# First attention stages put in another order, key sums as a column beside the values, and another order in VectorE's attention loop

### Which function is being tuned?

```
x: (16, 250, 128) float32, LOUT = 123
h = tok(x)                      # per batch and feature: window of 128 steps, weights tau**k, times 1 / sum of tau**k
h = h + attn0(layernorm(h))     # below
h = h + ffn0(layernorm(h))      # 8 experts, each takes its top tokens
h = h + attn1(layernorm(h))     # 8 heads, softmax over 123 tokens, own token masked
h = h + ffn1(layernorm(h))      # 8 experts, top 1

def attn0(x):                   # linear attention, 8 heads of 16
    q, k, v = x @ wq.T + bq, x @ wk.T + bk, x @ wv.T + bv
    q, k = elu(conv3(q)) + 1, elu(conv3(k)) + 1      # causal depthwise convolution of 3 taps
    v = conv3(v)
    KV = einsum("bhsd,bhse->bhde", k, v)
    Z = 1 / einsum("bhsd,bhd->bhs", q, k.sum(axis=2) + 1e-6)
    a = einsum("bhde,bhsd,bhs->bhse", KV, q, Z) @ wo.T + bo
    x = ln(x + a)
    return ln(x + mlp(x))
```

### What does the change do?

In the first stages VectorE makes the weights times taps, their low parts and the key and value bias, which GpSimd made before. The sum of taps for the bias comes from three products on TensorE with diagonal matrices. Groups 1 to 3 of the first normalisation go from VectorE to ScalarE, and the lists of TensorE, ScalarE and VectorE are put in another order. The squares for the sum of powers stand between the scans of the first group. A column of ones stands beside the values of each batch (`kvt` has 257 columns a batch instead of 256), so that one product gives values and key sum; its result is evacuated two batches at a time instead of four. In the attention loop VectorE's weight copies, reciprocals, residual and statistics are in another order, and TensorE issues the second scores ahead of its wait for the last queries and keys.

```diff
...
@@ -422,25 +424,38 @@
                 group_to_features(g, z, norm_[0], ps[6 + g % 2], z_tr[0])
 
             def y_across(g):
-                group_to_tokens(g, yT, filt_y, ps[(0, 1, 2, 5)[g]], y_tr)
+                if g == 3:
+                    pe.wait_ge(zlo_ev, 2)
+                group_to_tokens(g, yT, filt_y, ps[Y_BANK[g]], y_tr)
 
             y_across(0)
+            pe.wait_ge(diag_s, 2)
+            pe.wait_ge(wc_in, 16)
+            for j, t in enumerate((kv_diag[0], kv_diag[1], ident[0:L, 0:L])):
+                last = mm(ps[4][0:L, 0:2 * D], t, wc[0:L, j * 3 * D + D:(j + 1) * 3 * D], start=j == 0, stop=j == 2)
+            last.then_inc(tapsum_mm, 1)
             y_across(1)
             z_across(0)
+            pe.wait_ge(h_in, 1)
+            queries(0)
+            z_across(1)
+            keys_values(0, (0, 1))
             y_across(2)
-            z_across(1)
+            keys_values(0, (2, 3))
+            pe.wait_ge(h_in, 2)
+            queries(1)
+            y_across(3)
             pe.wait_ge(h_in, 3)
-            queries(0)
-            keys_values(0)
-            y_across(3)
+            pe.wait_ge(bias_s, 1)
+            keys_values(1, (0, 1))
             z_across(2)
-            queries(1)
+            keys_values(1, (2, 3))
+            queries(2)
             pe.wait_ge(h_in, 4)
-            keys_values(1)
             z_across(3)
-            for g in (2, 3):
-                queries(g)
-                keys_values(g)
+            keys_values(2)
+            queries(3)
+            keys_values(3)
             for g in range(G):
                 pe.wait_ge(k_elu, g + 1)
                 if g == 0:
@@ -451,9 +466,8 @@
                     pe.wait_ge(kvp_s, 2 * G)
                 for i in range(BG):
                     b = BG * g + i
-                    k_b = kvt[:, b, 0:D]
-                    mm(ps[nd_banks[g][0]][:, i * D:(i + 1) * D], k_b, kvt[:, b, D:], start=True, stop=True)
-                    last = mm(ps[nd_banks[g][1]][:, i:i + 1], k_b, C("ones", L)[:, 0:1], start=True, stop=True)
+                    last = mm(ps[nd_banks[g][i // 2]][:, (i % 2) * (D + 1):(i % 2 + 1) * (D + 1)], kvt[:, b, 0:D],
+                              kvt[:, b, D:], start=True, stop=True)
                 last.then_inc(kv_mm, 1)
             for g in range(G):
                 pe.wait_ge(kv_ev, g + 1)
@@ -665,11 +679,12 @@
             scores(0)
             for n in range(N_EARLY, len(PROJ)):
                 projections(n)
-            pe.wait_ge(q4_ev, 2 * NP)
-            pe.wait_ge(k4_ev, 2 * NP)
             for i in range(1, NP + 1):
                 if i < NP:
                     scores(i)
+                if i == 1:
+                    pe.wait_ge(q4_ev, 2 * NP)
+                    pe.wait_ge(k4_ev, 2 * NP)
                 weights_across(i - 1, 0)
                 if i >= 2:
                     project(i - 2)
...
+            h_rows(1)
             act.wait_ge(taps_s, 1)
-            fn(w_hi[:, 0:9 * D], w_taps, ACT.Copy).then_inc(taps_hi, 1)
-            h_rows(1)
+            fn(w_hi[:, 0:9 * D], w_taps, ACT.Copy).then_inc(taps_s, 1)
             z_high(0)
+            normalise(0, h_row, z, 1)
             scale_y(2)
-            h_rows(2)
             z_high(1)
             scale_y(3)
+            h_rows(2)
             q_parts(0)
+            normalise(0, h_row, z, 2)
             h_rows(3)
             k_parts(0)
             z_high(2)
             q_parts(1)
+            normalise(0, h_row, z, 3)
+            z_high(3)
             k_parts(1)
-            z_high(3)
             for g in (2, 3):
                 q_parts(g)
                 k_parts(g)
...
@@ -1026,24 +1047,8 @@
             last.then_inc(pads, 1)
             pool.wait_ge(cc_in, 16)
             pool.wait_ge(wa_in, 16)
-            pool.wait_ge(wc_in, 16)
-
-            nc.gpsimd.tensor_tensor(w_taps.rearrange("p (j c) -> p j c", j=3), A("wqkv")[:, None, :].to_broadcast([128, 3, 3 * D]),
-                                    wc[:, 0:9 * D].rearrange("p (j c) -> p j c", j=3), ALU.mult).then_inc(taps_s, 1)
-
-            rsqrt(0, (0,))
-            pool.wait_ge(taps_hi, 1)
-            nc.gpsimd.tensor_tensor(w_lo[:, 0:9 * D], w_taps, w_hi[:, 0:9 * D].bitcast(F32), ALU.subtract).then_inc(taps_lo, 1)
-            rsqrt(0, (1, 2))
-
-            tap = [wc[0:L, j * 3 * D + D:(j + 1) * 3 * D] for j in range(3)]
-            own(nc.gpsimd.tensor_scalar(kv_bias, tap[0], C("tap0", L), None, ALU.mult))
-            own(nc.gpsimd.tensor_scalar(tap[1], tap[1], C("tap1", L), None, ALU.mult))
-            own(nc.gpsimd.tensor_tensor(kv_bias, kv_bias, tap[1], ALU.add))
-            own(nc.gpsimd.tensor_tensor(kv_bias, kv_bias, tap[2], ALU.add))
-            own(nc.gpsimd.tensor_tensor(kv_bias, kv_bias, wc[0:L, WC["b"][0]:WC["b"][1]], ALU.mult))
-            nc.gpsimd.tensor_tensor(kv_bias, kv_bias, wc[0:L, WC["cb"][0]:WC["cb"][1]], ALU.add).then_inc(bias_s, 1)
-            rsqrt(0, (3,))
+
+            rsqrt(0)
             for g in range(G):
                 pool.wait_ge(norm_[0], g + 1)
                 nc.gpsimd.tensor_tensor(grp(zb, g), grp(z, g), A("bo")[0:L, None, :].to_broadcast([L, BG, D]),
...
-            n = 2
-            while n < K:
+            def squared():
 
                 own(V.scalar_tensor_tensor(tk[:, 5, :], tk[:, 4, :], 1.0, tk[:, 5, :], ALU.add, ALU.mult))
                 own(V.tensor_tensor(tk[:, 4, :], tk[:, 4, :], tk[:, 4, :], ALU.mult))
-                n *= 2
-            assert n == K
-            own(V.reciprocal(norm, tk[:, 5, :]))
-            own(V.tensor_scalar(npow, tk[:, 4, :], -1.0, None, ALU.mult))
+
+            def scan(b):
+                return V.tensor_tensor_scan(filt[:, b, 1:], tau[:, b:b + 1].to_broadcast([128, LIN]), xT[:, b, :],
+                                            0.0, ALU.mult, ALU.add)
 
             def window(g):
                 dve.wait_ge(x_in[g], 16)
                 bs = range(BG * g, BG * g + BG)
-                for b in bs:
-                    last = V.tensor_tensor_scan(filt[:, b, 1:], tau[:, b:b + 1].to_broadcast([128, LIN]), xT[:, b, :],
-                                                0.0, ALU.mult, ALU.add)
-                own(last)
+                if g == 0:
+
+                    for b in bs[:-1]:
+                        scan(b)
+                        squared()
+                    own(scan(bs[-1]))
+                    for n in range(3):
+                        squared()
+                    assert 2 << 6 == K
+                    own(V.reciprocal(norm, tk[:, 5, :]))
+                    own(V.tensor_scalar(npow, tk[:, 4, :], -1.0, None, ALU.mult))
+                else:
+                    for b in bs:
+                        last = scan(b)
+                    own(last)
                 for b in bs:
                     last = V.scalar_tensor_tensor(col(yT, b), filt[:, b, 0:L], npow[:, b:b + 1], filt[:, b, K:K + L],
                                                   ALU.mult, ALU.add)
...
@@ -1206,8 +1222,20 @@
             window(0)
             window(1)
             stats_0(0)
-
             dve.wait_ge(wa_in, 16)
+            dve.wait_ge(wc_in, 16)
+
+            V.tensor_tensor(w_taps.rearrange("p (j c) -> p j c", j=3), A("wqkv")[:, None, :].to_broadcast([128, 3, 3 * D]),
+                            wc[:, 0:9 * D].rearrange("p (j c) -> p j c", j=3), ALU.mult).then_inc(taps_s, 1)
+            norm_0(0)
+            stats_0(1)
+            dve.wait_ge(taps_s, 2)
+            V.tensor_tensor(w_lo[:, 0:9 * D], w_taps, w_hi[:, 0:9 * D].bitcast(F32), ALU.subtract).then_inc(taps_s, 1)
+            z_low(0)
+            window(2)
+            window(3)
+            z_low(1)
+
             own(V.tensor_scalar(q_fix[:, 0:3], A("qcw"), A("bq"), None, ALU.mult))
             own(V.scalar_tensor_tensor(q_fix[:, 0:1], q_fix[:, 0:1], -1.0, q_fix[:, 1:2], ALU.mult, ALU.subtract))
             own(V.tensor_tensor(q_fix[:, 3:4], q_fix[:, 2:3], q_fix[:, 0:1], ALU.subtract))
@@ -1215,20 +1243,14 @@
             own(V.tensor_scalar(q_fix[:, 4:5], q_fix[:, 3:4], -1.0, None, ALU.mult))
 
             own(V.tensor_tensor(q_fix[:, 1:2], q_fix[:, 0:1], q_fix[:, 1:2], ALU.add))
-            norm_0(0)
-            window(2)
-            stats_0(1)
-            z_low(0)
-            norm_0(1)
-            window(3)
+            fix_q(0)
             stats_0(2)
-            z_low(1)
-            norm_0(2)
-            fix_q(0)
+            dve.wait_ge(tapsum_mm, 1)
+            own(V.tensor_tensor(kv_bias, ps[4][0:L, 0:2 * D], wc[0:L, WC["b"][0]:WC["b"][1]], ALU.mult))
+            V.tensor_tensor(kv_bias, kv_bias, wc[0:L, WC["cb"][0]:WC["cb"][1]], ALU.add).then_inc(bias_s, 1)
             bias_kv(0)
             stats_0(3)
             z_low(2)
-            norm_0(3)
             fix_q(1)
             elu(0)
             bias_kv(1)
@@ -1240,11 +1262,15 @@
                 elu(g)
             for g in range(G):
                 dve.wait_ge(kv_mm, g + 1)
```

(54 more changed lines are left out.)

### What does the profiler show before the change?

The page is one execution under the profiler, slowest core; times in us unless marked ns, Lnnn a source line. Parts: engine busy times, 40 slices in busy tenths (PEclk is TensorE's granted clock), DMA queues, the critical chain, the costliest instruction groups (busy, mean ns, idle before and its releaser), DMA issues.

```text
span 420.5 us, 6847 instructions
## 1 busy us (share of the span) xinstructions
PE 314.2 (75%) x2305; PEld 249.3 (59%) x2306; DVE 247.5 (59%) x657; ACT 201.6 (48%) x558; POOL 156.6 (37%) x192
## 2 busy tenths in 40 slices
PE   0229699868436499997799669999988418899993
PEld 0119599733226365576688657778878404666662
DVE  5985856841951823337576667778877462444442
ACT  1423353289555173336475858887772002333330
POOL 0435740050755450007300215445441023767753
PEclk9999989969855599999999869999999557999998
DMA  8920000000000000000399984065613102122120
GB/s 300 410 39 0 2 1 2 2 1 0 0 0 2 1 0 0 2 0 0 98 183 123 161 164 46 2 229 204 245 49 93 29 16 60 55 70 69 56 58 7
DMA packets 26767, 29.19 MB, mean 69 GB/s; under 512 B 17138, under 2 KB 22229, under 8 KB 26224
## 3 DMA queue, kind: packets, MB, share of 16 engines
q1 hardware_dynamic: 24896, 24.75, 22.9%
q0 software_dynamic: 1840, 4.03, 3.5%
HBM read 21.72 MB, written 7.55 MB: 70 GB/s over the span
## 4 chain that ended last, share of the span: by engine, by line
PE 45%; DVE 33%; ACT 7%; issue 5%; POOL 5%; DMA 3%; POOLq 0%; DVEq 0%; ACTq 0%
PE ps L362 7%; PE ps L566 5%; DVE nmax L1356 5%; PE ps L723 4%; PE ps L738 4%; PE ps L514 3%; PE ps L537 3%; DMA arena<-rows,take 3%; PE ps L574 3%; DVE st L1123 3%; PE ps L634 3%; DVE ps L1355 2%; DVE arena L1161 2%; PE ps L607 2%; PE ps L507 2%
## 5 line engine op out<-in xcount | busy, mean ns | idle before, releaser
L362 PE MATMUL ps<-cc,arena 123*123 123x123 f32 (+5 forms) x435 | 70.6, 297 | 60.5 <-ACT arena L787 19.2
L362 PEld LDWEIGHTS ps<-cc,arena 123*123 123x123 f32 (+5 forms) x435 | 55.6, 169 | 90.2 <-issue 49.6
L1078 POOL TENSOR_TENSOR arena<-arena,sums 123x492 f32<-123x492 f32 x32 | 31.6, 1006 | 75.3 <-DVE sums L1361 75.1
L930 ACT ACTIVATE arena<-ps,nmax 123x123 f32<-123x123 f32 x128 | 45.3, 403 | 12.8 <-DVE nmax L1356 12.8
L1014 POOL TENSOR_TENSOR shift<-mv,cc 123x4 f32<-123x4 f32 x16 | 4.5, 280 | 84.0 <-DVE mv L1126 83.1
L972 ACT ACTIVATE arena<-ps 128x128 f32<-128x128 f32 x23 | 6.4, 278 | 56.7 <-PE ps L362 56.7
L1090 POOL DMA_INDIRECT arena<-rows,take x23 | 22.7, 988 | 26.1 <-DVE take L1469 19.4
L930 ACT ACTIVATION_READ_ACCUMULATOR arena<-ps,nmax 123x1 f32 x128 | 31.5, 246 | 0.0
L1100 POOL DMA_INDIRECT out<-arena,give x23 | 23.1, 1006 | 20.3 <-DVE arena L1493 15.5
L1484 DVE TENSOR_TENSOR arena<-ps,arena 128x512 f32<-128x512 f32 x23 | 15.9, 692 | 24.3 <-PE ps L723 24.3
L723 PE MATMUL ps<-arena 128*128 x46 | 26.2, 654 | 3.1 <-issue 2.5
(11 more groups left out here) (231 smaller groups left out, 799.2 us busy)
## 6 DMA issues: line engine op xcount, KB each, us to landing
arena<-fw SPq DMA_DIRECT2D x2, 2048.0 KB, 9.9
v_rows<-wb_sb SPq DMA_DIRECT2D x4, 960.0 KB
arena<-v_rows SPq DMA_DIRECT2D x4, 960.0 KB
arena<-fb SPq DMA_DIRECT2D x1, 2560.0 KB, 10.0
wb_sb<-wb SPq DMA_DIRECT2D x1, 2392.0 KB, 14.6
arena<-xT SPq DMA_DIRECT2D x4, 500.0 KB, 7.2
rows<-arena SPq DMA_DIRECT2D x8, 240.0 KB
arena<-wc SPq DMA_DIRECT2D x1, 832.0 KB, 8.3
```

The source lines that it names most:

```text
L362: return nc.tensor.transpose(out, in_, ident[0:p, 0:p])
L930: last = fn(col(es[i % 2][u % 2], 4 * (u // 2) + a), ps[4 + u][0:L, a * L:(a + 1) * L], ACT.Exp, bias=nmax[:, u, a:a + 1], accum_out=sums[ ...
L1078: nc.gpsimd.tensor_tensor(half, half, sums[:, 2 * (i % 2) + 1, u, :, None].to_broadcast([L, 4, L]), ALU.mult).then_inc(es_n, 1)
```

### What were the times without the change?

| | us |
|---|---|
| median of 3 runs (421.5 to 423.77) | 423.46 |
| the profiled execution's own time | 422.34 |
| its span in the profile | 420.5 |
| VectorE busy | 247.5 (59%) |
| ScalarE busy | 201.6 (48%) |
| TensorE busy (matmul) | 314.2 (75%) |
| GpSimd busy | 156.6 (37%) |
| one normalisation of 128 columns on ScalarE, line 787, mean | 0.483 |

### What was expected?

The prediction took the chain of waits to run through VectorE in all three changed places. Gains of 9 + 1.8 + 2 + 1.7 = 14.5 us took 423.46 to 409 us, 8 times in 10 between 403 and 416.

### Did it help?

The kernel now needs 3.0% less time.

The changed kernel takes 409.96 us as the median of four runs (408.65 to 412.74), the kernel before 423.62 (421.5 to 424.34): a ratio of 0.9697, with a 95% interval of 0.9658 to 0.9735, so 13.7 us or 3% faster. Ratios and their intervals leave out runs more than 1.5% above the fastest of the same kernel. The profiled execution took 410.02 us, its span is 408.2.

What follows compares the result with a forecast made beforehand.

Steps and rivals of the forecast that it cites:

- First stages, 9 us: First stages: work taken off VectorE starts the first split product near 23 us, not 31.99, and key sums 9 us earlier.
- the windows behind the first products: First stages: window passes 2 and 3 now stand behind the first group's products, so not all the earlier start lasts; unpriced.
- Squares between the scans, nothing: First stages: the squares are as many and as serial as before; putting them between scans gives nothing by itself.
- Key sums, 1.8 us: Key sums: sixteen pairs of one-column products go, 0.12 us a pair; against one more column elsewhere, 1.8 us gained.
- VectorE's halved evacuations keep pace: Key sums: VectorE's evacuations, in halves, should keep pace with TensorE's products; part of the 1.8 us claim.
- Attention loop, 1.7 and 2 us: Attention loop: second scores under the last key copies, 1.7 us once; earlier weight copy, 0.3 us in seven rounds, 2 us.
- a sum of 14.5: Whole kernel: expected gain in us, 9 in first stages, 1.8 in key sums, 2 and 1.7 in the attention loop.
- The way to no gain: ScalarE makes each group wait, key sums start no earlier, a lower clock takes the rest: 423 us; within 0.5%, chance 0.03.

### Why was the prediction right in time, and wrong on its first cause?

The prediction said 409 us, between 403 and 416; it is 409.96. The main cause of the measured outcome is the new order in the first stages, which starts the first split product (a product of high and low fp32r parts for the first queries) at 23.45 us and not at 31.99. VectorE's subtraction that makes the first group's low part, and so releases that product, now stands ahead of the windows (scans and combines) of groups 2 and 3. With both windows put ahead of it, and all else as changed, the kernel took 416.38 us: 6.4 of the 13.7 us hang on that place.

**First stages, 9 us: the size held, the cause did not.** The key sums start 8.89 us earlier. The prediction explained this by work taken off VectorE: two GpSimd passes over the weights had stretched its combine (3.47 us instead of 1.12) and its first normalisation (3.31 instead of 1.11), three normalisations go to ScalarE, and the key bias leaves GpSimd. It counted the windows behind the first products as a cost. That is the step that failed. The two stretched rows, less the 1.4 us estimated for each pass on VectorE, come to less than 2 us, and the rest of the 9 had no price. With the passes put back on GpSimd alone, the combine took 3.47 us again, yet the first product came only 1.59 us later and the first reciprocal of the attention output 1.42. VectorE's own two passes, 1.32 us each, give back more than half of what the shorter rows return. The windows of groups 2 and 3 lie on the chain in either order (23.34 to 30.25 us in the changed kernel), and standing behind the low part costs them 0.6 us.

Of the 8.89 us, 8.54 are gained ahead of the first product, as four lines of the kernel before help to see:

```profile
28.45 0.64 DVE L1178 TENSOR_TENSOR z_lo<-ps,z_hi 128x492 fp32r<-128x492 f32 x1
31.25 1.08 PE L362 MATMUL ps<-cc,arena 123*128 123x123 f32 x4 [1.35 <-DVE arena L1134]
...
42.59 1.29 DVE L1193 TENSOR_TENSOR arena<-ps,arena 123x512 f32<-123x512 f32 x2 [3.91 <-POOL arena L1045]
...
46.82 3.73 DVE L1134 TENSOR_SCALAR arena<-arena,mv,rs 123x128 f32<-123x128 f32 x4
```

The low part was ready at 29.09 us, but the first product followed 2.90 us later: TensorE's list had the second group's transposes ahead of it (31.25), and they wait for the second normalisation. In the changed kernel the low part is ready at 23.34 us and the product follows 0.11 us later. From there to the first product of the key sums it takes 33.92 us before and 33.57 in the changed kernel, 33.55 with the windows put ahead and 33.40 with the passes on GpSimd: what delays the first product delays the key sums as much. TensorE's list carries this. In the changed kernel the first group's products stand ahead of group 2's transposes and run under the windows, and the statistics of group 2 start at 32.16 us; with the windows first the products follow them, and these statistics start at 39.01. TensorE's old list was not put back, so its share is read from the traces and not tested.

The key bias and the three normalisations were not tried by themselves either. In the kernel before VectorE waited 3.91 us, up to 42.59, for GpSimd's operations on the bias, and the fourth normalisation took 3.73 us beside GpSimd's passes while TensorE waited 3.72 us for it. Both waits are gone, but the changed kernel has others there (TensorE waits 1.13 us for a normalisation on ScalarE, up to 43.96, and 1.93 us ahead of the key sums), and the stretch from the first product to the key sums is only 0.35 us shorter.

The Trainium skill (GPSIMD Engine Reference, section 1, Specifications) says that GpSimd shares its SBUF interfaces with VectorE and contends with VectorE's instructions that read two inputs from SBUF or run in a mode of two ports. The traces agree: the combine, with two SBUF inputs, went from 1.12 to 3.47 us under a GpSimd pass of 2.7 us; a subtraction with one input from PSUM took 0.67 us under such a pass and 0.66 without.

**Squares between the scans, nothing: right.** The first combine starts at 10.88 us, before at 10.87.

**Key sums, 1.8 us: mis-sized, and the failed claim is that VectorE's halved evacuations keep pace.** (An evacuation is VectorE's copy of a product's result out of PSUM.) From first product to first reciprocal the kernel before takes 8.34 us and the changed one 7.64: 0.70 us. TensorE's products became 3.46 us shorter (7.27 to 3.81), nearly twice the 1.8 us of the sum. But VectorE, busy until 59.78 us, then needs 1.22 us for each group in two halves, where the kernel before needed 0.89 for a whole one, and its eight evacuations of 0.61 us end the stage.

The prediction had no term for TensorE's clock here. With the key sums put back as before, seven of ten runs took 415 to 419 us, and none of ten of the changed kernel was over 412.74. In a trace of the old form TensorE paused for 1.93 us ahead of the key sums and began them at 56.91 us; the granted clock went from 1.00 to 0.50 (from 2.4 to 1.2 GHz) at 59.3 us and stayed there until 72.9, and the stage took 15.50 us. In a second trace of the changed kernel, with the same pause, the clock stood at 0.50 for 3.4 us, and the stage took 7.65: VectorE's evacuations hid those 3.4 us, and no run shows whether they would hide 13.6. In the three runs of the old form with a mean granted clock of 0.904 or 0.905 it cost nothing (409.35 to 410.39 us). Why the clock falls in one run and not in another, and why it stayed low longer with the old form, was not settled.

**Attention loop, 1.7 and 2 us: right in sum, the parts the other way.** The prediction expected 1.7 us once, from second scores that run under the last key copies, and 0.3 us in each round, from a weight copy that no longer stands behind statistics. The start of the second scores gives 2.71 us (9.00 to 11.71 gained). Rounds went from 9.20 to 8.78 us, 0.43 us each, and TensorE, not VectorE, now sets them; but the last rounds, in which VectorE normalises between maxima, give part of it back, and the rounds add 1.46 us. The loop's part alone brought the kernel before from 422.87 to 420.19 us, and 4.2 us inside the loop by its trace.

**What the sum left out.** Of the 9.59 us gained at the first reciprocal, 0.6 are gone by the loop. From the first gather to the end the changed kernel took 78.4 us against 76.9, in code that the change does not touch; a second profile of the changed kernel had 77.6 there, and the other kernels 77.3 to 78.5. So much of this is a spread between executions; of the kernel before there is one trace only, which leaves the rest open. So a sum of 14.5 met 12.3 us between the two profiled spans, and 13.7 between the medians.

**The way to no gain**, that ScalarE with three more normalisations in turn holds every group up, did not come about: the key sums start 8.89 us earlier, and ScalarE sat idle for 3.26 us from 46.9 us on while VectorE worked.

### What carries over to other kernels?

Before costing the work that a change takes off a busy engine, look at what stands in that engine's list ahead of the one instruction that releases another engine. Here the place of 6.9 us of windows, ahead of or behind a 0.66 us subtraction, moved the first reciprocal by 6.88 us and the time by 6.4; two GpSimd passes put back in VectorE's way moved them by 1.42 and 2.7, the last within overlapping intervals. When a stage is shortened on one engine, look for who ends it next: products shorter by 3.46 us brought 0.7 us, because the evacuation they feed was the longer part. And take more than one run before judging a stage on TensorE: a single run at about 410 us would not have shown that seven of ten runs of the old key sums take 415 to 419.

### What did the runs show of the hardware?

TensorE's granted clock stayed at 0.50 for 13.6 us (59.3 to 72.9) in one trace of the kernel with the key sums as before, and for 17.1 us (57.1 to 74.2) in the other, while TensorE was busy without a break; pairs of products in the key sums took 0.86 us there instead of 0.45. A pause of 1.9 us stood ahead of the key sums in all six traces with the new first stages: behind it the clock fell in four of them, within 2.4 us of TensorE's restart, and stayed at 1.00 in two.

A GpSimd pass over 1,152 columns cost VectorE most of the time that the pass took. Four combines took 3.47 us instead of 1.12 while the pass ran for 2.67. With the loop's part of the change alone, where the first stages are those of the kernel before, the combines took 1.12 us and the four scans behind them, which met a pass of 3.25 us, 4.68 instead of 2.31: 2.35 us lost in one trace and 2.37 in the other, on whatever work met the pass. Four scans that overlapped the last 0.64 us of another pass, and small operations after it, took 0.5 us longer (2.88 instead of 2.38).
